# Order of the work ahead of the attention heads, two sums of the rotary embedding on TensorE, and key transfers issued from two queues

## The chip, the cores and the metric

The kernel runs on the eight cores of one Trainium2 chip. Every core works alone: no data passes between cores. The metric is the device time of the slowest core in microseconds (us), the median over runs. The trace is of one execution, read on core 3, the slowest.

## What is computed

`x` is (2, 1024, 128) in float32. One block is a half-weighted feed-forward part, attention, and the same feed-forward part again:

```python
x = x + 0.5 * ffn(layernorm(x))      # xk, xr: mu * x + (1 - mu) * x_prev
x = x + attn(layernorm(x))           # 16 heads of 64, rotary q and k, causal softmax
x = x + 0.5 * ffn(layernorm(x))
# ffn: sigmoid(xr @ Wr.T) * (relu(xk @ Wk.T)**2 @ Wv.T)
# rotary: q * cos + rotate(q) * sin, rotate swaps neighbours (-x2, x1)
```

## The kernel before

Four cores share a batch entry. Each computes the first feed-forward part and the keys for all 1024 tokens, and queries for its own 256 tokens, which with one halo row per block of 128 make NQ = 264 columns. Semaphores order the engines, and each engine takes its list strictly as written.

**Ahead of the heads.** The first feed-forward part runs in three groups of tokens (0 is the 8 halo rows, 1 and 2 are 512 tokens each). GpSimd computes `rstd` (L387), VectorE normalizes (L598), TensorE transposes (L813), ScalarE copies out of PSUM. GpSimd also prepares the value weights (L405), whose products with the output weights TensorE forms (L864), and the second parts `weight_rests` (L413) of the query and key weights. Every number that goes into a float32r matmul is split into a rounded head (a ScalarE copy) and a rest (a subtraction); for the tokens that is L513 and L658.

**Rotary units.** Heads come in four quads of four. A quad has three units: the queries (264 columns), and the keys in two halves of 512. A unit is two projections (`project`, L894, three matmuls each), four products with the cosine and sine tables on VectorE (`products`, L678), two sums (GpSimd, L438), two heads (ScalarE `round_unit`, L531) and two rests (GpSimd, L442). Unit (0, 2), the last of quad 0, has its sums and rests on VectorE (`rotate_quickly`, L689 and L693). `products` of the last unit of quad 1 stand between the maximum and `reduce_max` of head 0. The units of quads 2 and 3 run inside the head loop, at h = 1, 2, 3 and 5, 6, 7; the query unit comes first.

**Stacks.** SyncE alone issues all transfers. `stack_queries(g)` waits for the query rests, stores four heads to a scratch in HBM (L320), waits until they have landed, and loads them back (L329 to L331). `stack_keys(h)` issues four transfers to `KS` (L348) and two to `KB` (L351), 128 KB each. Its order is: queries of quad 0, keys of heads 0 to 3, the tokens' own round trip through HBM (L361 to L365), queries of quad 1, keys 4 to 7, and so on.

**A head.** `first_scores` (L908, the mask at L918) multiply `KS` by `QS`. ScalarE starts the maximum (`begin_max`, L540), VectorE goes on (`maximum`, L707), TensorE transposes it (L945), VectorE reduces (L712), TensorE makes rows (`max_rows`, L951), VectorE writes them into `QB` (`shift_rows`, L724). `second_scores` (L929) add the shift, ScalarE takes exponentials (L549), TensorE weighs the tokens (L966) and projects out (L983). In the loop TensorE's order is second scores of h, first scores of h + 1 (part 2), first scores of h + 2 (part 0), the maximum of h + 1, first scores of h + 2 (part 1), so the keys of head h + 2 are needed in the middle of step h. After the loop the last feed-forward part follows.

## Time and profile before

| | us |
|---|---|
| median of 3 runs (185.59 to 187.44) | 185.67 |
| profiled execution | 186.06 |
| its span on core 3, the slowest (others 181.7 to 183.8) | 184.3 |
| TensorE busy, share of the span | 143.9, 78% |
| VectorE busy | 124.5, 68% |
| GpSimd busy | 67.6, 37% |
| ScalarE busy | 61.8, 34% |
| the chain that ended last | TensorE 49%, DMA 14%, SyncE's queue 14%, VectorE 9%, GpSimd 6% |

The execution's time is 1.8 us more than the span of its slowest core. Busy time of TensorE is by modelled ends of pipelined matmuls. A float32 matmul leaves two records, a float32r matmul one.

### The profile page before, as it was taken

The page shows a single profiled execution, that of the slowest core. Times are in us where ns is not written, and L with a number is a line of the kernel's source. Part 1 is how long each engine was busy: PE and PEld are TensorE (multiplying, and loading weights), DVE is VectorE, ACT ScalarE, POOL GpSimd, SP SyncE. Part 2 cuts the span into 40 slices and gives each one's busy share as a digit, 9 for nine tenths or more (in the row PEclk, how much of TensorE's full clock was granted, in tenths as well). Part 3 has the DMA queues.
Part 4 walks back from the last instruction along what each step waited for, and adds up shares of the span by engine and source line. Part 5 has one row for each costly group of instructions (what it writes and reads, how often), then busy time and mean ns, then how long its engine had stood idle before and what let it go on. Part 6 is the DMA issues. An engine that isn't in the chain of part 4 may idle for free.

```text
span 184.3 us, 2970 instructions; the slowest of 8 cores (181.7 to 184.3 us)
## 1 busy us (share of the span) xinstructions
PE 143.9 (78%) x981; PEld 127.4 (69%) x981; DVE 124.5 (68%) x347; ACT 61.8 (34%) x139; POOL 67.6 (37%) x81
## 2 busy tenths in 40 slices
PE   0069985129609488998999999999999999997291
PEld 0055774018407486987999999999999999986181
DVE  0779817667997785468896889987666767533402
ACT  3046324111221455042355333366243342261001
POOL 3540398413948809030948324488000000000200
PEclk9999999555985855599999999999999999999758
DMA  4999940000469995399974999957769500000001
GB/s 92 202 196 192 371 157 2 0 0 0 119 152 245 214 206 126 94 231 239 222 167 130 239 241 219 215 128 169 173 146 203 114 4 0 0 0 4 0 0 29
DMA packets 12834, 24.15 MB, mean 131 GB/s; under 512 B 2728, under 2 KB 8979, under 8 KB 12435
## 3 DMA queue, kind: packets, MB, share of 16 engines
q1 hardware_dynamic: 12819, 23.96, 55.4%
q8 instruction: 8, 0.13, 0.3%
q14 instruction: 7, 0.06, 0.1%
HBM read 8.93 MB, written 2.43 MB: 62 GB/s over the span
## 4 chain that ended last, share of the span: by engine, by line
PE 49%; DMA 14%; SPq 14%; DVE 9%; POOL 6%; issue 5%; ACT 1%; POOLq 0%; DVEq 0%
PE PS L966 18%; DMA bv<-in_bv 8%; PE PS L983 6%; SPq L348 6%; PE PS L929 6%; PE PS L908 5%; PE PS L894 4%; DMA KS<-parts_k 3%; PE PS L945 3%; SPq L351 3%; DVE rt L678 2%; POOL parts_k L405 2%; DMA q_scratch<-parts_q 2%; DVE rt L689 2%; PE PS L951 2%
## 5 line engine op out<-in xcount | busy, mean ns | idle before, releaser
L966 PE MATMUL PS<-early,XN 128*128 128x264 f32 (+7 forms) x256 | 46.4, 317 | 0.0
L707 DVE TENSOR_TENSOR early<-PS,early 128x231 f32<-128x231 f32 (+6 forms) x112 | 32.8, 293 | 12.3 <-PE PS L918 7.8
L966 PEld LDWEIGHTS PS<-early,XN 128*128 128x128 f32 x256 | 38.1, 194 | 2.0
L438 POOL TENSOR_TENSOR rt<-rt 128x512 f32<-128x512 f32 (+1 forms) x22 | 23.3, 1081 | 20.9 <-DVE rt L678 20.9
L908 PE MATMUL PS<-QS,KS 128*128 128x264 f32 (+7 forms) x128 | 27.9, 323 | 0.6 <-DMA KS<-parts_k 0.6
L549 ACT ACTIVATE early<-PS 128x496 f32<-128x496 f32 (+1 forms) x48 | 21.0, 502 | 17.0 <-PE PS L929 17.0
L678 DVE SCALAR_TENSOR_TENSOR rt<-PS,b_all,rope_k 128x512 f32<-128x512 f32 x32 | 22.2, 743 | 2.0 <-PE PS L894 1.8
L908 PEld LDWEIGHTS PS<-QS,KS 128*128 128x128 f32 x128 | 21.4, 209 | 1.6 <-DMA KS<-parts_k 0.8
L894 PE MATMUL PS<-xs,ws 128*128 128x512 f32 x48 | 17.5, 503 | 5.1 <-DVE rt L678 5.1
L442 POOL TENSOR_TENSOR parts_k<-rt,parts_k 128x512 f32<-128x512 f32 x14 | 18.0, 1304 | 7.1 <-ACT parts_k L531 7.1
L540 ACT ACTIVATE early<-PS 128x264 f32<-128x264 f32 x16 | 6.2, 390 | 38.2 <-PE PS L918 38.2
L929 PE MATMUL PS<-QB,KB 96*128 96x264 f32 (+7 forms) x128 | 18.7, 292 | 0.2 <-DVE QB L724 0.2
L813 PE MATMUL PS<-ident,XN 128*128 128x128 f32 (+2 forms) x18 | 4.5, 383 | 18.1 <-DVE XN L598 18.1
L929 PEld LDWEIGHTS PS<-QB,KB 96*128 96x128 f32 x128 | 17.3, 209 | 0.4 <-issue 0.3
L894 PEld LDWEIGHTS PS<-xs,ws 128*128 128x128 f32 x48 | 10.9, 246 | 7.8 <-DVE rt L678 5.8
L813 PEld LDWEIGHTS PS<-ident,XN 128*128 128x128 f32 (+2 forms) x18 | 2.9, 194 | 19.1 <-DVE XN L598 12.0
L457 POOL TENSOR_TENSOR var_eps<-mv,eps 88x3 f32<-88x3 f32 x1 | 0.2, 189 | 43.1 <-DVE mv L785 43.1
L712 DVE TENSOR_REDUCE neg_max<-PS 88x3 f32<-88x384 f32 x16 | 8.8, 553 | 9.2 <-PE PS L945 9.2
L983 PE MATMUL PS<-VO,Y 128*88 128x130 f32 x96 | 14.0, 283 | 0.8 <-ACT Y L556 0.5
L739 DVE SCALAR_TENSOR_TENSOR XQ<-PS,recip,XQ 88x128 f32<-88x128 f32 x48 | 13.8, 340 | 1.0 <-POOL XQ L453 0.5
L598 DVE TENSOR_SCALAR XN<-X,mv,rstd 128x128 f32<-128x128 f32 (+2 forms) x18 | 9.5, 668 | 6.6 <-POOL rstd L387 6.5
L983 PEld LDWEIGHTS PS<-VO,Y 128*88 128x88 f32 x96 | 10.9, 158 | 1.3 <-issue 0.6
(100 smaller groups left out, 200.5 us busy)
## 6 DMA issues: line engine op xcount, KB each, us to landing
KS<-parts_k SPq DMA_DIRECT2D x64, 128.0 KB, 3.0
KB<-parts_k SPq DMA_DIRECT2D x32, 128.0 KB, 2.7
q_scratch<-parts_q SPq DMA_DIRECT2D x16, 132.0 KB, 2.4
QS<-q_scratch SPq DMA_DIRECT2D x8, 264.0 KB, 4.5
rope_k<-in_rope_k SPq DMA_DIRECT2D x1, 2048.0 KB, 18.9
QB<-q_scratch SPq DMA_DIRECT2D x4, 264.0 KB, 5.2
rt<-in_w SPq DMA_DIRECT2D x1, 1024.0 KB, 7.4
rope_q<-in_rope_q SPq DMA_DIRECT2D x1, 528.0 KB, 14.7
```

Source lines behind the costliest of these rows:

```text
L348: sp.dma_start(KS[HALF * a:HALF * (a + 1), slot, :].bitcast(F32), parts_k[rows, g % 2, a, :]).then_inc(k_loaded[slot], 16)
L438: pool.tensor_tensor(place[:, 2 * half, :], place[:, 2 * half, :], place[:, 3 - 2 * half, :], ALU.add).then_inc(sums_ready, 1)
L442: pool.tensor_tensor(unit_parts(g, u, 2 + half), place[:, 2 * half, :], unit_parts(g, u, half), ALU.subtract).then_inc(part_rests_ready, 1)
L549: act.activation(PT[:, h % 2, PART_START[part]:PART_START[part] + n], PS[:, bank_of(h, part), 0:n], ACT.Exp).then_inc(exps_ready, 1)
L678: dve.scalar_tensor_tensor(out=rt[:, n % 2, 2 * half + k, cols], in0=PS[:, fill_bank(fill), cols], scalar=b_all[:, g, what:what + 1], in1= ...
L707: dve.tensor_tensor(place, PS[:, bank_of(h, part), start:start + cols_of(b)], place, ALU.max).then_inc(max_steps, 1)
L739: dve.scalar_tensor_tensor(out=XQ[:, t, :], in0=bank[:, t, 0:E], scalar=recip[:, h % 2, t:t + 1], in1=XQ[:, t, :], op0=ALU.mult, op1=ALU.a ...
L894: done = pe.matmul(place, weights[:, a, :], tokens[:, b, :], start=(n == 0), stop=(n == 2))
L908: pe.matmul(bank[:, start:start + cols_of(b) + extra(b)], KS[:, slot, b * P:(b + 1) * P], QS[:, h % Q_RING, b * PITCH - extra(b):], start= ...
L929: done = pe.matmul(bank[:, start:start + cols_of(b) + extra(b)], KB[:, slot, b * P:(b + 1) * P], QB[:, h % Q_RING, b * PITCH - extra(b):], ...
L966: done = pe.matmul(PS[:, Y_BANK, b * PITCH:NQ], XN[:, b, :], PT[:, h % 2, col:col + cols_of(b)], start=(b == 0), stop=(b == PARTS[2][-1][0]))
L983: done = pe.matmul(PS[0:QT, out_bank(h), t * OUT_PITCH:(t + 1) * OUT_PITCH], Y[:, h % 2, t * QT:(t + 1) * QT], VO[:, h, :], start=True, st ...
```

## The change

SyncE loads the biases and tables later and in pieces, the output weights after them. GpSimd makes all weight rests first and the value weights in four parts around the last normalization. The first key half is unit 0 and the queries are unit 1. The sums of the units (0, queries) and (0, 2) are made by TensorE: it multiplies the products by the identity (float32) and accumulates in PSUM; ScalarE takes the heads and VectorE the rests out of PSUM. The value products are spread between these matmuls. The tokens' round trip goes first on SyncE. The queries of quad 0 are loaded in two pairs. Head 0's two heads' stacks and its `KB` are issued by ScalarE, and of every later head the two `KB` transfers; SyncE issues the rest. `stack_queries(1)` stands after the keys of head 2, where it stood after those of head 3. ScalarE rounds unit (1, queries) after the exponentials of head 0, where it did so before `begin_max(0)`. `QB` and `KB` hold the shift rows at partition 64 (before: 0), the ones come by a transfer in place of a VectorE memset (L623), and the first feed-forward part writes its halves into PSUM. The diff, cut:

```diff
-UNIT_Q = 0
+UNIT_Q = 1
...
-QUICK_UNIT = (0, 2)
+SUMMED_UNITS = [(0, UNIT_Q), (0, 2)]
+SUM_BANKS = ((3, 4), (0, 1))
+VO_BANKS = (2, 3, 4, 2)
...
             sp.dma_start(w_raw, w_in).then_inc(weights_loaded, 16)
-            sp.dma_start(b_all[:, :, :], b_in).then_inc(weights_loaded, 16)
-            for n, source in enumerate((wv_in, wo_in)):
-                sp.dma_start(wvo[:, n, :, :], source).then_inc(value_weights_loaded, 16)
+            sp.dma_start(wv, wv_in).then_inc(value_weights_loaded, 16)
             sp.dma_start(bv[:, :], bv_in).then_inc(value_weights_loaded, 16)
-            sp.dma_start(rope_q[:, :, :], rope_q_in).then_inc(tables_loaded, 16)
-            sp.dma_start(rope_k[:, :, :], rope_k_in).then_inc(tables_loaded, 16)
+            sp.dma_start(b_all[:, :, :], b_in).then_inc(biases_loaded, 16)
+            sp.dma_start(rope_k[:, :, 0:CHUNK], rope_k_in[:, :, 0:CHUNK]).then_inc(key_table_loaded[0], 16)
+            sp.dma_start(rope_q[:, :, :], rope_q_in).then_inc(query_table_loaded, 16)
+            sp.dma_start(rope_k[:, :, CHUNK:S], rope_k_in[:, :, CHUNK:S]).then_inc(key_table_loaded[1], 16)
+            sp.dma_start(wo, wo_in).then_inc(value_weights_loaded, 16)
...
+            sp.wait_ge(keys_ones_set, 1)
+            sp.dma_start(KB[DK:DK + QTILES, :, :].bitcast(F32), ones[:, :].unsqueeze(1).to_broadcast([QTILES, K_RING, S])
+                         ).then_inc(ones_loaded, 16)
...
+                for a in stacks:
+                    if h == 0 and a == 0:
+                        sp.wait_ge(pe_heads_ready, 4)
+                    elif h == 0 and a == 2:
+                        sp.wait_ge(part_rests_ready, 2 * pool_units(0, 0))
+                        sp.wait_ge(pe_rests_ready, 3)
+                    elif h == 0 and a == 3:
+                        sp.wait_ge(pe_rests_ready, 4)
...
+            sp.wait_ge(pe_rests_ready, 2)
+            for h in range(QUAD):
+                store_query(0, h, first_pair_stored if h < 2 else q_stored)
+            sp.wait_ge(first_pair_stored, 32)
+            load_queries(0, 0, 2, first_pair_loaded)
+            stack_keys(0, (2, 3))
+            sp.wait_ge(q_stored, q_stores(1))
+            load_queries(0, 2, QUAD, q_loaded[0])
             for g in range(QUADS):
-                stack_queries(g)
                 for h in range(QUAD * g, QUAD * (g + 1)):
-                    stack_keys(h)
...
+                    if h:
+                        stack_keys(h, range(4))
+                    if h in (2, 2 * QUAD - 1, 3 * QUAD - 1):
+                        stack_queries(g + 1)
...
+                heads = slice(QUAD * quad, QUAD * (quad + 1))
+                pool.tensor_tensor(wv[:, heads, :], wv[:, heads, :],
+                                   wv_first[:, heads].unsqueeze(2).to_broadcast([DK, QUAD, E]),
+                                   ALU.subtract).then_inc(value_weights_ready, 1)
...
+            for g in range(QUADS):
+                weight_rests(g)
             norm_scale(1, 0, GROUP_TILES[0], rows_of(1, GROUP_TILES[0][0]))
             norm_scale(1, 1, GROUP_TILES[1], rows_of(1, GROUP_TILES[1][0]))
-            weight_rests(1)
-            weight_rests(2)
+            pool.wait_ge(normalized, 5)
+            pool.wait_ge(value_weights_loaded, 48)
+            pool.tensor_copy(wv_first[:, :], wv[:, :, 0]).then_inc(value_weights_ready, 1)
+            pool.wait_ge(value_weights_ready, 1)
+            value_weights(0)
+            value_weights(1)
             norm_scale(1, 2, GROUP_TILES[2], rows_of(1, GROUP_TILES[2][0]))
-            weight_rests(3)
+            pool.wait_ge(normalized, 6)
+            value_weights(2)
+            value_weights(3)
+            pool.wait_ge(value_weights_ready, 1 + QUADS)
+            pool.tensor_copy(wv[:, :, 0], bv[:, :]).then_inc(value_weights_ready, 1)
...
+            act.wait_ge(weights_loaded, 16)
+            for g in range(QUADS):
+                act.activation(ws[:, 0, g, :], w_raw[:, g * 4 * P:(g + 1) * 4 * P],
+                               ACT.Copy).then_inc(weight_heads_ready, 1)
...
+            def round_summed(k):
+                (g, u), cols = SUMMED_UNITS[k], slice(0, unit_cols(SUMMED_UNITS[k][1]))
+                for half in range(2):
+                    act.wait_ge(pe_sums_ready, 2 * k + half + 1)
+                    act.activation(unit_parts(g, u, half).bitcast(F32R), PS[:, SUM_BANKS[k][half], cols],
+                                   ACT.Copy).then_inc(pe_heads_ready, 1)
+            def copy_vo(g):
+                act.wait_ge(vo_summed, g + 1)
+                act.activation(VO[:, QUAD * g:QUAD * (g + 1), 0:E],
+                               PS[:, VO_BANKS[g], :].rearrange("p (h e) -> p h e", e=E), ACT.Copy).then_inc(vo_ready, 1)
...
+            def stack_heads(h, to_ks):
+                g, slot = h // QUAD, h % K_RING
+                rows = slice(HALF * (h % QUAD), HALF * (h % QUAD + 1))
+                if h == 0:
+                    act.wait_ge(pe_heads_ready, 4)
+                elif h >= QUAD:
+                    act.wait_ge(part_heads_ready, pool_heads(g, UNITS - 1, 1))
+                if h >= K_RING:
+                    act.wait_ge(shifted, score_no(h - K_RING, 3))
+                for a in range(2):
+                    if to_ks:
+                        act.dma_start(KS[HALF * a:HALF * (a + 1), slot, :].bitcast(F32),
+                                      parts_k[rows, g % 2, a, :]).then_inc(k_loaded[slot], 16)
+                for a in range(2):
+                    act.dma_start(KB[HALF * a:HALF * (a + 1), slot, :].bitcast(F32),
+                                  parts_k[rows, g % 2, a, :]).then_inc(kb_loaded[slot], 16)
             def begin_max(h):
...
-            for unit in FIRST_UNITS[:-2]:
-                round_unit(*unit)
+            round_unit(0, 0)
+            round_summed(0)
+            copy_vo(0)
+            act.wait_ge(part_rests_ready, 2)
+            round_summed(1)
+            stack_heads(0, True)
+            for g in range(1, QUADS):
+                copy_vo(g)
+            stack_heads(1, False)
             begin_max(0)
-            round_unit(*FIRST_UNITS[-2])
+            stack_heads(2, False)
+            round_unit(1, 0)
             begin_max(1)
+            stack_heads(3, False)
...
-                    round_unit(*FIRST_UNITS[-1])
+                    round_unit(1, UNIT_Q)
+                    round_unit(1, 2)
...
                     copy_weighted(h - 1)
+                    if h + 3 < H:
+                        stack_heads(h + 3, False)
...
+            def split_summed(k):
...
+                    dve.wait_ge(pe_heads_ready, 2 * k + half + 1)
+                    dve.tensor_tensor(unit_parts(g, u, 2 + half), PS[:, SUM_BANKS[k][half], cols],
+                                      unit_parts(g, u, half), ALU.subtract).then_inc(pe_rests_ready, 1)
+            split_tokens(0)
+            split_tokens(1)
+            normalize(1, 2, *group(1, 2), X, XN)
+            products(0, 0, 0)
+            split_tokens(2)
+            products(0, 0, 1)
+            products(0, UNIT_Q, 0)
+            products(0, UNIT_Q, 1)
+            products(0, 2, 0)
+            split_summed(0)
+            products(0, 2, 1)
+            split_summed(1)
...
-            for unit in FIRST_UNITS[:-1]:
+            for unit in FIRST_UNITS[UNITS:-1]:
                 for half in range(2):
                     products(*unit, half)
-                if unit == QUICK_UNIT:
-                    rotate_quickly()
...
+            reduce_max(0)
+            maximum(1, 0)
+            shift_rows(0)
             products(*FIRST_UNITS[-1], 0)
-            reduce_max(0)
-            shift_rows(0)
-            maximum(1, 0)
             maximum(1, 1)
             products(*FIRST_UNITS[-1], 1)
...
+            def value_products(g):
+                if g == 0:
+                    pe.wait_ge(value_weights_ready, 2 + QUADS)
+                    pe.wait_ge(query_rests_ready, 3)
+                elif g < 3:
+                    pe.wait_ge(pe_rests_ready, g)
+                else:
+                    pe.wait_ge(vo_ready, 1)
+                for k in range(QUAD):
+                    h = QUAD * g + k
...
+            def begin_sums(k):
...
+                    pe.wait_ge(products_ready, 4 * n + 1 + a)
+                    pe.matmul(PS[:, SUM_BANKS[k][a], cols], ident[:, :], products_place(n)[:, a, cols],
+                              start=True, stop=False)
+            def end_sums(k):
...
+                    pe.wait_ge(products_ready, 4 * n + 3 + a)
+                    pe.matmul(PS[:, SUM_BANKS[k][a], cols], ident[:, :], products_place(n)[:, 3 - a, cols],
+                              start=False, stop=True).then_inc(pe_sums_ready, 1)
+            transpose_group(1, 0)
+            transpose_group(1, 1)
+            project(0, 0, 0)
+            transpose_group(1, 2)
+            project(0, 0, 1)
+            project(0, UNIT_Q, 0)
+            project(0, UNIT_Q, 1)
+            project(0, 2, 0)
+            begin_sums(0)
+            project(0, 2, 1)
+            end_sums(0)
+            value_products(0)
+            project(1, 0, 0)
+            begin_sums(1)
+            value_products(1)
+            end_sums(1)
+            value_products(2)
+            value_products(3)
+            project(1, 0, 1)
+            for unit in FIRST_UNITS[UNITS + 1:]:
...
             pe.wait_ge(mask_ready, 2)
-            pe.wait_ge(keys_ones_set, 1)
```

## Rows read from the trace of the kernel before

**Rows 1.** Page, part 2, the whole span in 40 slices of 4.6 us: the granted TensorE clock.
```profile
PEclk9999999555985855599999999999999999999758
```

**Rows 2.** Busy time by stretch: each engine's us and instructions, PEclk, DMA share, GB/s.
```profile
60.40:63.80 3.40, 1.41 (x16) 1.27 (x16) 2.75 (x9) 1.33 (x3) 3.40 (x3) 1.00 0.91 213
...
85.81:184.30 98.49, 89.26 (x699) 83.15 (x699) 64.46 (x204) 34.99 (x83) 26.29 (x25) 0.96 0.51 117
```

**Rows 3.** Chain that ended last, in order of time: start, length, engine, line.
```profile
101.44 0.82 PE PS L929 x8
...
107.81 0.82 PE PS L929 x8
```

**Rows 4.** Timeline of SyncE, 44 to 100 us: start, length, line, transfer, count.
```profile
47.13 1.78 SPq L320 DMA_DIRECT2D q_scratch<-parts_q  x4
...
50.78 0.65 SPq L329 DMA_DIRECT2D QS<-q_scratch  x1
...
53.75 2.44 SPq L348 DMA_DIRECT2D KS<-parts_k  x4
...
71.85 2.97 SPq L320 DMA_DIRECT2D q_scratch<-parts_q  x4
...
76.94 0.65 SPq L329 DMA_DIRECT2D QS<-q_scratch  x1
```

**Rows 5.** Timeline of all engines, 0 to 60 us: start, length, engine, line, operation.
```profile
15.81 2.19 ACT L486 ACTIVATE ws<-rt 128x512 fp32r<-128x512 f32 x4 [1.69 <-DMA b_all<-in_b]
...
21.34 1.02 PE L825 MATMUL PS<-early,ffn_w 128*128 128x512 f32 x2
...
21.66 3.94 POOL L405 TENSOR_TENSOR parts_k<-parts_k,wv_first 64x2048 f32<-64x2048 f32 x1
...
29.13 3.02 DVE L598 TENSOR_SCALAR XN<-X,mv,rstd 128x128 f32<-128x128 f32 x4 [0.92 <-POOL rstd L387]
...
38.29 1.12 PE L813 MATMUL PS<-ident,XN 128*128 128x128 f32 x4 [5.43 <-DVE XN L598]
...
41.30 1.66 PE L894 MATMUL PS<-xq,ws 128*128 128x264 f32 x6 [1.90 <-issue]
...
49.90 3.17 DVE L689 TENSOR_TENSOR rt<-rt 128x512 f32<-128x512 f32 x2
```

**Rows 6.** Groups by line and shape: count, busy us, mean ns, idle time before.
```profile
L678 DVE SCALAR_TENSOR_TENSOR rt<-PS,b_all,rope_k 128x512 f32<-128x512 f32 x32 | 22.2, 743 | 2.0 <-PE PS L894 1.8
...
L678 DVE SCALAR_TENSOR_TENSOR rt<-PS,b_all,rope_q 128x264 f32<-128x264 f32 x16 | 6.9, 487 | 2.9 <-PE PS L894 2.8
...
L442 POOL TENSOR_TENSOR parts_q<-rt,parts_q 128x264 f32<-128x264 f32 x8 | 5.8, 747 | 13.4 <-ACT parts_q L531 13.4
...
L413 POOL TENSOR_TENSOR ws<-rt,ws 128x512 fp32r<-128x512 f32 x4 | 5.0, 1261 | 0.0
```

**Rows 7.** Timeline of all engines, 48 to 73 us: start, length, engine, line, operation.
```profile
59.32 0.75 PE L908 MATMUL PS<-QS,KS 128*128 128x264 f32 x2
...
60.71 2.41 DVE L707 TENSOR_TENSOR early<-PS,early 128x231 f32<-128x231 f32 x7 [2.02 <-ACT early L540]
...
65.93 1.89 PE L929 MATMUL PS<-QB,KB 96*128 96x264 f32 x8
...
69.30 0.39 ACT L540 ACTIVATE early<-PS 128x264 f32<-128x264 f32 x1 [1.10 <-PE PS L918]
...
71.84 1.50 PE L929 MATMUL PS<-QB,KB 96*128 96x264 f32 x6
```

**Rows 8.** Timeline of all engines, 73 to 100 us, as rows 7.
```profile
78.18 0.50 PE L908 MATMUL PS<-QS,KS 128*128 128x264 f32 x2
...
80.59 1.06 PE L929 MATMUL PS<-QB,KB 96*128 96x264 f32 x8 [0.20 <-DVE QB L724]
...
85.81 0.49 PE L908 MATMUL PS<-QS,KS 128*128 128x264 f32 x2 [0.60 <-DMA KS<-parts_k]
...
88.49 1.07 PE L929 MATMUL PS<-QB,KB 96*128 96x264 f32 x8
```

More of the change, by code:

```diff
@@ L103, in pool_units @@
 def pool_units(quad, unit):
-    return unit_no(quad, unit) + 1 - ((quad, unit) > QUICK_UNIT)
+    return unit_no(quad, unit) + 1 - sum(1 for x in SUMMED_UNITS if x <= (quad, unit))
 def macaron(nc, x_in, halo_in, w_in, b_in, wv_in, wo_in, bv_in, bo_in, rope_k_in, rope_q_in, wr_t, wk_t, wv_t, mu_in,
@@ L277, in unit_parts, with tokens_of, products_place, pool_heads @@
                 return parts_q[:, part, :]
-            return parts_k[:, quad % 2, part, (unit - 1) * CHUNK:unit * CHUNK]
+            return parts_k[:, quad % 2, part, tokens_of(unit)]
+        def tokens_of(unit):
+            half = unit // 2
+            return slice(half * CHUNK, (half + 1) * CHUNK)
+        def products_place(n):
+            return parts_k[:, 0, :, CHUNK:S] if n == 0 else rt[:, (n + 1) % 2, :, :]
+        def pool_heads(quad, unit, half):
+            return 2 * pool_units(quad, unit) - 1 + half
+        def q_stores(quads):
+            return 16 * (QUAD * quads - 2)
         def query_columns(part, g):
@@ L445, in _ @@
             for unit in FIRST_UNITS:
-                if unit != QUICK_UNIT:
+                if unit not in SUMMED_UNITS:
                     rotate(*unit)
@@ L652, in _, with split_tokens @@
             update_residual(2)
-            normalize(1, 2, *group(1, 2), X, XN)
-            for g in range(3):
+            def split_tokens(g):
                 n = BLOCKS if g == 0 else CHUNK
@@ L672, in products @@
                     else:
-                        dve.wait_ge(part_rests_ready, 2 * pool_units(*before))
+                        dve.wait_ge(part_rests_ready, 2 * pool_units(*divmod(n - 2, UNITS)))
                 dve.wait_ge(filled, fill + 1)
                 what = half if u == UNIT_Q else 2 + half
-                table = rope_q[:, :, :] if u == UNIT_Q else rope_k[:, :, (u - 1) * CHUNK:u * CHUNK]
-                for k in range(2):
-                    dve.scalar_tensor_tensor(out=rt[:, n % 2, 2 * half + k, cols], in0=PS[:, fill_bank(fill), cols],
+                table = rope_q[:, :, :] if u == UNIT_Q else rope_k[:, :, tokens_of(u)]
@@ L855, in _ @@
             project_values(2)
-            pe.wait_ge(value_weights_ready, 3)
-            for g in range(QUADS):
-                if g >= 2:
-                    pe.wait_ge(vo_ready, g - 1)
-                for k in range(QUAD):
-                    h = QUAD * g + k
-                    done = pe.matmul(PS[:, 4 + g % 2, k * E:(k + 1) * E], wvo[:, 0, h, :], wvo[:, 1, h, :],
-                                     start=True, stop=True)
-                done.then_inc(vo_summed, 1)
-            for g in range(3):
-                transpose_group(1, g)
             def project(g, u, half, h=0):
```

188 lines of the change are left out of this document (94 added, 94 removed).

## Prediction

> **What bounds the kernel now.** I read the busy shares first, then busy time by stretch, then the chain that ended last, then the timelines of SyncE and of all engines around 20 to 90 us. From the first scores of head 4 on, TensorE is the bound: it is busy 89.3 of 98.5 us, the 9 us missing are mostly the last feed-forward part, and nothing in this change touches them [rows 2]. So the end moves with one event. I take the start of the second scores of head 3, 88.49 us [rows 8], as the mark: a head step after it is the same work in both kernels. Ahead of the mark three things count. Up to 59.3 us the work is a relay between engines in which each waits for another. From 53.75 to 85.81 SyncE hardly rests, and at 85.81 TensorE has waited 0.6 us for head 4's keys [rows 4, 8]. And the granted clock: it is at full speed around 46 to 53 us, falls by 55, is full for a short while near 60, and then stays at half until about 77 [rows 1]. In 60.4 to 63.8 TensorE was busy 1.41 of 3.4 us [rows 2], and the half clock followed.
>
> **Weight rests and value weights.** Before, GpSimd works 3.94 us on the value weights (L405, 21.66), then one weight rest, then the `rstd` on which the normalization at 29.13 waits [rows 5]. In the new kernel the four weight rests come first: 4 x 1.26 = 5.0 us [rows 6]. They can begin at about 18.0, because ScalarE's four copies (2.19 us) come after its first relus instead of at 15.81 [rows 5], so they end at 23.0. From the end of L413's first rest (25.6 + 1.3 + a little, 27.1) to 29.13 it took 2.0 us; so the normalization begins at 25.1. It took 3.02 us with GpSimd at work beside it [rows 5]; now GpSimd waits for it, and I take 2.1. It ends at 27.2 instead of 32.15: 5.0 us gained.
>
> **Second half of the tokens.** From 32.15 to the transposes at 38.29 it took 6.1 us [rows 5]: 33.3 in the new kernel. In between GpSimd must do half of the value weights (3.94 / 2 + 0.2 = 2.2 us), from 27.2 to 29.4, before the `rstd` that is due at about 29.9. That is hidden if the output weights, now behind the tables in the queue, have landed by 27.7. If they land at 29, up to 1.3 us are added. I take 0.3. From the transposes to the query projection it took 3.0 us (38.29 to 41.30) [rows 5]; the products of unit 0, which now stand in VectorE's list between the splits, fill its waits. So the query projection starts at 36.4 (before 41.30).
>
> **Sums on TensorE.** VectorE then has (0, 0, 1), both query halves and (0, 2, 0): 2 x 0.743 + 4 x 0.487 + 2 x 0.743 = 4.9 us [rows 6], to 41.3. A float32 matmul of 512 columns shows two records in 1.02 us at full clock [rows 5]; in a row I take 0.9, for 264 columns half of that, and twice as much at the half clock, at which this stretch begins; before, the full clock was back about 5 us after the projections began at 41.30 [rows 1, 5], and I take the same. The projections, the four sums of 264 columns and the third projection end at 42.8; ScalarE's heads and VectorE's rests (0.42 and 0.43 each) put the query rests at 43.8. Then VectorE makes (0, 2, 1), to 45.3, but TensorE has four value products, a projection, two sums of 512 and four value products ahead of the second pair: 0.9 + 0.9 + 1.8 + 0.9 = 4.5 us, then 1.8 for the pair: 49.1. With 0.63 and 0.69 for the last head and rest the keys are ready at 50.4. Taken away: two VectorE sums of 3.17 us in all [rows 5] and GpSimd's for the queries. Before, the same keys were ready at 54.5 (L689 ends at 53.07, then head and rest). Cost unknown: the sums might be hidden altogether (-1) or find the clock at half throughout (+2).
>
> **First scores.** After 50.4 VectorE makes four products of (1, 0) and two of the queries of quad 1, 4 x 0.743 + 2 x 0.487 = 3.9 us, and only then may TensorE write the last projection, 1.0 us, ahead of the first scores: 55.3. The keys of head 0 land a little earlier: SyncE's last issue for them ends at 51.0 and landing takes about 3.5. Before, they started at 59.32 [rows 7]: 4.0 us gained. ScalarE now issues eight transfers in front of `begin_max(0)`. If each costs what it does on SyncE, 2.44 / 4 = 0.61 us [rows 4], they end at 55.3, just in time; at 0.1 us nothing changes, at 1 us the maximum starts 3 us late.
>
> **Second scores of head 0.** From the first scores to the second it took 6.6 us (59.32 to 65.93) [rows 7]. One product (0.65) no longer stands before the reduction, while `maximum(1, 0)`, with its wait for `begin_max(1)`, now does (0.3): 6.3 us, so 61.6. Still 4.3 gained. Two products of unit (1, 2) then stand where one did; the second scores of head 1 start at 68.7 (before 71.84 [rows 7]), 3.1 gained.
>
> **Where it goes.** `stack_queries(1)` now stands in front of the keys of head 3. It waits for the rests of the quad 1 queries, and these wait for ScalarE's rounding, which now stands behind the exponentials of head 0 and `begin_max(2)`. That copy began 3.37 us after the second scores (65.93 to 69.30) [rows 7]; with the table load, which now stands later on ScalarE, I take 3.9 + 0.4: 65.9. The first head is there at 66.4, GpSimd's two rests take 2 x 0.747 [rows 6]: 67.9. SyncE, which has issued head 2's keys by 57.9, has waited 10 us. Its store and landing took 3.65 us (47.13 to 50.78) on quiet queues [rows 4] and 5.1 on busy ones; 71.5. From the first load of queries to the use of the keys behind it it took 8.9 us (76.94 to 85.81) [rows 4, 8] and at most 8.5 at the start (50.78 to 59.32); 80.2 us for the keys of head 3. TensorE asks for them at about 75.8: second scores of head 1 at 68.7, then what took 4.6 us at full clock in step 2 (80.59 to 85.2) [rows 8], plus 2.5 for the half clock. It stands for 4.4 us with nothing to do; behind `first_scores(3, 0)` in its list wait the maximum of head 2, the weighing and all else. `begin_max(3)` on ScalarE waits for it too, and behind that `copy_weighted(0)`.
>
> After such a gap the clock falls again. From `first_scores(3, 0)` to the second scores of head 2 it took 2.4 us (78.18 to 80.59) [rows 8], a step with a query unit takes 6.37 (101.44 to 107.81) [rows 3]: 8.8 at full clock, and I add 2.0 for half clock over a good part of the first step, as in the step from 71.84 to 80.59, 8.75 us for about 6.4 at full clock [rows 3, 7, 8]. The mark: 80.2 + 8.8 + 2.0 = 91.0, with the doubts above rounded down to 90.8, against 88.49: +2.3 us.
>
> **The head loop.** ScalarE issues two transfers in each step, 1.2 us of a step of 5.65 or more, after its last copy; at SyncE's price the exponentials of the next head start at most 0.4 us later, and the matmuls that use them come a microsecond later still. Nothing is added. Over 1 us each they would tell. The transfers themselves share the engines: 0.91 busy at 213 GB/s while SyncE alone issued [rows 2], so six transfers of 128 KB take 3.7 us a head whoever issues them. The Trainium skill (DMA: Bandwidth & Descriptors, "Issuing engines are not separate DMA queues") says that issues from several engines run on the same 16 engines and save the time of issuing alone. By that rule the keys of heads 1 to 3 take 11 us, by SyncE's own issue time (2.44 a head) 7.3 us; either fits before head 3 if the queries do not stand between, so the sum keeps its value.
>
> **The sum.** 186.06 + 2.3 = 188.4 for the profiled execution; it is 0.4 above the median, so 188.0 against 185.67.
>
> **Rivals.** (a) *The keys of head 3 hold TensorE, but the clock stays up, or the relay ahead is a microsecond or two quicker.* Then the mark is at 88 to 90: the gap removed gives 91.0 - 2.0 = 89.0, and earlier second scores of head 0 shift all behind it. 185 to 187.2. For it: the gap is short if TensorE asks late. Against: the half clock that followed the idle stretch at 60.4 to 63.8 [rows 1, 2].
> (b) *The keys of head 3 are not late; faster.* If the second scores of head 0 come by 58, or the rests by 63.5, nothing waits, and the 4 us won at the first scores stay, less 0.5: 182. The point from which it decides is keys landed by 76 in place of 80.2. For it: GpSimd's sums of those queries are done by 62. Against: the wait is in ScalarE's list, and the list is strict.
> (c) *ScalarE's issues or the output weights cost more*: 1 us for each issue delays `begin_max(0)` by 3 us, and the value weights 1.3: 190.5 to 192.
> (d) *The change does not do what it says*: the rests are ready no earlier than before because TensorE's sums run at half clock throughout. Then the first scores gain 2 in place of 4, and the mark slips by 2 more: 190.
>
> **Chances.** Forecast (mark 1.5 to 4 us late) 0.48; (a) 0.25; (b) 0.17; (c) and (d) 0.10 together. A range for 8 in 10 takes in a part of (b) and of (c): 182.8 to 190.4; the forecast's own is 187.0 to 189.8. About 1% is what a measurement of this kernel can tell from no change. Slower by over 1% (above 187.5): most of the forecast, 0.35, and 0.09 of (c) and (d), 0.44. Faster (below 183.8): (b) and a little of (a), 0.20. The rest, 0.36, is within.
>
> **What would show it.** Right: first scores of head 0 near 55.3; query rests of quad 1 near 68, after a wait of about 10 us of SyncE at the stores; TensorE's longest idle time of the head loop in front of `first_scores(3, 0)`, released by the transfer to `KS`, near 76 to 80; half clock after it; second scores of head 3 near 91. Wrong: the keys landing before TensorE asks, a ScalarE that rounds the queries before 63, or a stall inside the later head steps.

## The result, and the profile after

| | before | after |
|---|---|---|
| median of 4 runs each (us) | 185.79 (185.59 to 187.44) | 195.89 (195.34 to 201.01) |
| ratio, 95% interval | | 1.0513 (1.0434 to 1.0593) |
| profiled execution | 186.06 | 195.65 |
| span of the slowest core (cores) | 184.3 (core 3) | 193.5 (core 7; 190.7 to 193.5) |
| first scores of head 0 | 59.32 | 56.15 |
| second scores of head 3, the mark | 88.49 | 96.37 |
| second scores of head 4 | 95.53 | 104.68 |
| from there to the end of the span | 88.8 | 88.8 |

Slower by 5%, where 1.3% was forecast. Medians and ranges are of all runs, ratios of the fast ones alone: some executions, as the 201.01 us above, are some per cent longer, with a lower granted clock on one core or more. The last row says that from head 4 on the two kernels take the same time: 184.3 - 95.53 and 193.5 - 104.68 are both 88.8 us. All that changed the time lies ahead of it.

The page of the kernel after, parts 3, 5 and 6: ScalarE's queue, the first scores with their idle time, and the key transfers with the median time to landing.

```profile
q10 hardware_dynamic: 1632, 4.46, 10.2%
...
L1002 PE MATMUL PS<-QS,KS 128*128 128x264 f32 (+7 forms) x128 | 28.2, 327 | 7.0 <-DMA KS<-parts_k 7.0
...
KS<-parts_k SPq DMA_DIRECT2D x62, 128.0 KB, 4.7
KB<-parts_k ACTq DMA_DIRECT2D x32, 128.0 KB, 4.1
```

q10 is ScalarE's new queue: 4.46 MB. TensorE stands 7.0 us in front of first scores (L1002, L908 before), all of it for keys. Before, the keys landed 3.0 us (`KS`) and 2.7 us (`KB`) after their issue; now 4.7 and 4.1.

TensorE's timeline from 50 to 105 us, one line for each head: L1002 first scores, L1023 second scores (rows 7 and 8 answer to them).

```profile
56.15 0.39 PE L1002 MATMUL PS<-QS,KS 128*128 128x264 f32 x2
...
62.94 0.78 PE L1002 MATMUL PS<-QS,KS 128*128 128x264 f32 x2 [2.44 <-DMA KS<-parts_k]
...
65.33 1.89 PE L1023 MATMUL PS<-QB,KB 67*128 67x264 f32 x8 [0.64 <-DVE QB L825]
...
83.30 0.78 PE L1002 MATMUL PS<-QS,KS 128*128 128x264 f32 x2 [4.52 <-DMA KS<-parts_k]
...
86.78 1.90 PE L1023 MATMUL PS<-QB,KB 67*128 67x264 f32 x8
...
96.37 1.07 PE L1023 MATMUL PS<-QB,KB 67*128 67x264 f32 x8
...
104.68 1.07 PE L1023 MATMUL PS<-QB,KB 67*128 67x264 f32 x8
```

Two waits for keys, 2.44 us at head 1 and 4.52 us at head 3. Before, no core waited for keys at either of these heads, and none longer than 1.04 us at heads 0 to 4. Now all eight cores show both waits (2.44 to 2.83 and 3.20 to 4.52 us). The 3.2 us won at the first scores of head 0 are down to 0.6 at the second ones (65.33 against 65.93 [rows 7]); by the medians over the eight cores, 4.6 us are down to 1.6.

SyncE's timeline, 44 to 92 us: L343 query stores, L350 query loads, L384 keys.

```profile
44.40 1.77 SPq L343 DMA_DIRECT2D q_scratch<-parts_q  x4
...
55.02 6.36 SPq L384 DMA_DIRECT2D KS<-parts_k  x8
71.06 1.76 SPq L343 DMA_DIRECT2D q_scratch<-parts_q  x4
74.72 0.64 SPq L350 DMA_DIRECT2D QS<-q_scratch  x1
...
76.71 14.54 SPq L384 DMA_DIRECT2D KS<-parts_k  x20
```

SyncE is done with head 2's keys at 61.4 and stands until 71.06, when GpSimd's query rests come (L493, 69.60 to 71.04), since ScalarE rounds these queries only at 69.09. Only at 76.71 does it issue the keys of head 3.

### The profile page after: what moved, and what is told of

The parts are those of the page before. It is cut to its first block, busy times and chain, and to the rows that moved or that the text cites. A ratio compares the mean times of both kernels' runs of the same rounds, so it can differ in the third digit from the quotient of the medians.

```text
span 193.5 us, 3021 instructions; the slowest of 8 cores (190.7 to 193.5 us)
## 1 busy us (share of the span) xinstructions
PE 153.8 (79%) x997; PEld 133.4 (69%) x997; DVE 113.8 (59%) x346; ACT 61.2 (32%) x139; POOL 63.4 (33%) x80
## 3 DMA queue, kind: packets, MB, share of 16 engines
q10 hardware_dynamic: 1632, 4.46, 10.2%
## 4 chain that ended last, share of the span: by engine, by line
PE 57%; DMA 16%; SPq 10%; DVE 6%; POOL 4%; issue 3%; ACT 2%; POOLq 0%; ACTq 0%; DVEq 0%
PE PS L1060 18%; DMA parts_k<-in_wo 10%; PE PS L1023 7%; PE PS L1002 7%; PE PS L1078 6%; PE PS L985 6%; DMA KS<-parts_k 5%; SPq L384 3%; PE PS L1039 2%; PE PS L1102 2%; PE PS L1045 2%; PE PS L1111 1%; PE PS L1012 1%; POOL parts_k L493 1%; DMA q_scratch<-parts_q 1%
## 5 line engine op out<-in xcount | busy, mean ns | idle before, releaser
L1060 PE MATMUL PS<-early,XN 128*128 128x264 f32 (+7 forms) x256 | 48.3, 325 | 0.0
L1060 PEld LDWEIGHTS PS<-early,XN 128*128 128x128 f32 x256 | 39.9, 201 | 2.3
L1002 PE MATMUL PS<-QS,KS 128*128 128x264 f32 (+7 forms) x128 | 28.2, 327 | 7.0 <-DMA KS<-parts_k 7.0
L1002 PEld LDWEIGHTS PS<-QS,KS 128*128 128x128 f32 x128 | 21.9, 212 | 8.0 <-DMA KS<-parts_k 7.6
L489 POOL TENSOR_TENSOR rt<-rt 128x512 f32<-128x512 f32 (+1 forms) x18 | 19.4, 1096 | 19.1 <-DVE rt L773 19.1
L493 POOL TENSOR_TENSOR parts_k<-rt,parts_k 128x512 f32<-128x512 f32 x12 | 15.1, 1275 | 24.1 <-ACT parts_k L576 24.1
L773 DVE SCALAR_TENSOR_TENSOR rt<-PS,b_all,rope_k 128x512 f32<-128x512 f32 x28 | 19.7, 744 | 3.4 <-PE PS L985 3.3
L985 PE MATMUL PS<-xs,ws 128*128 128x512 f32 x48 | 18.3, 501 | 3.8 <-DVE xs L746 2.6
L617 ACT ACTIVATE early<-PS 128x264 f32<-128x264 f32 x16 | 6.3, 392 | 45.5 <-PE PS L1012 45.5
L1023 PE MATMUL PS<-QB,KB 67*128 67x264 f32 (+7 forms) x128 | 19.6, 300 | 0.6 <-DVE QB L825 0.6
L1023 PEld LDWEIGHTS PS<-QB,KB 67*128 67x128 f32 x128 | 18.1, 217 | 0.8 <-issue 0.7
L840 DVE SCALAR_TENSOR_TENSOR XQ<-PS,recip,XQ 88x128 f32<-88x128 f32 x48 | 13.8, 341 | 2.3 <-POOL XQ L504 1.8
L985 PEld LDWEIGHTS PS<-xs,ws 128*128 128x128 f32 x48 | 9.6, 227 | 6.1 <-issue 2.8
L1039 PE MATMUL PS<-ident,early 128*88 128x128 f32 x48 | 9.2, 307 | 3.1 <-DVE early L810 3.1
```

The costliest lines, as they stand in the source:

```text
L489: pool.tensor_tensor(place[:, 2 * half, :], place[:, 2 * half, :], place[:, 3 - 2 * half, :], ALU.add).then_inc(sums_ready, 1)
L493: pool.tensor_tensor(unit_parts(g, u, 2 + half), place[:, 2 * half, :], unit_parts(g, u, half), ALU.subtract).then_inc(part_rests_ready, 1)
L773: dve.scalar_tensor_tensor(out=products_place(n)[:, 2 * half + k, cols], in0=PS[:, fill_bank(fill), cols], scalar=b_all[:, g, what:what + ...
L840: dve.scalar_tensor_tensor(out=XQ[:, t, :], in0=bank[:, t, 0:E], scalar=recip[:, h % 2, t:t + 1], in1=XQ[:, t, :], op0=ALU.mult, op1=ALU.a ...
L985: done = pe.matmul(place, weights[:, a, :], tokens[:, b, :], start=(n == 0), stop=(n == 2))
L1002: pe.matmul(bank[:, start:start + cols_of(b) + extra(b)], KS[:, slot, b * P:(b + 1) * P], QS[:, h % Q_RING, b * PITCH - extra(b):], start= ...
```

## The experiments

One core's events carry some luck: the first scores of head 0 lie up to 3 us apart among the eight cores of one kernel (53.21 to 56.15 in the kernel after). So below, the rows show the slowest core of each kernel, lengths are read within one core, and where two kernels' events are compared, the medians over the eight cores stand beside them. Each kernel's ratio is to the kernel before, run on the same chip. Beside the four kernels that change only the order or the issuing engine of the kernel after, its median was 186.74 us. Beside the other four, on another chip, it was 187.57: the two made from the kernel before, the early bias addition and the sums on VectorE. For these four the ratio says more than the microseconds.

**The queries of quad 1 behind the keys of head 3.** From the kernel after:

```diff
-                    if h in (2, 2 * QUAD - 1, 3 * QUAD - 1):
+                    if h in (QUAD - 1, 2 * QUAD - 1, 3 * QUAD - 1):
                         stack_queries(g + 1)
```

> The changed kernel with one line other: SyncE issues the queries of quad 1 after the keys of head 3, as before the change, instead of after those of head 2. Theory 1 (the wait of SyncE's list for the query rests holds up head 3's keys): TensorE no longer stands 4.5 us in front of the first scores of head 3; they begin near 79 instead of 83.3, the clock comes back earlier, and the profiled execution takes 187 to 189 us. Theory 2 (the transfers share the engines with the KB transfers that ScalarE issues early, and this makes the keys late): the gap of 2.4 us in front of the first scores of head 1 stays, and so does most of the loss, 193 to 196 us.

Measured: 188.91 us, ratio 1.0114 (1.0067 to 1.0161). TensorE's timeline, the first scores of heads 1 and 3 and the second ones of heads 2 and 3:

```profile
63.37 0.78 PE L1002 MATMUL PS<-QS,KS 128*128 128x264 f32 x2 [2.81 <-DMA KS<-parts_k]
...
80.20 0.50 PE L1002 MATMUL PS<-QS,KS 128*128 128x264 f32 x2
...
82.61 1.06 PE L1023 MATMUL PS<-QB,KB 67*128 67x264 f32 x8 [0.21 <-DVE QB L825]
...
88.98 1.07 PE L1023 MATMUL PS<-QB,KB 67*128 67x264 f32 x8
```

Busy time in the stretch from there to the mark; the column before the last two is the granted clock:

```profile
80.20:89.00 8.80, 8.53 (x76) 8.02 (x75) 7.05 (x20) 3.82 (x9) 3.59 (x3) 1.00 1.05 224
```

The wait at head 3 is gone, and with it 7.4 us at the mark (96.37 to 88.98; 7.3 by the medians). It was only 4.5 us long, and the first scores of head 3 come just 3.1 us earlier, since TensorE asks for them later here. The larger part is the clock: from the first scores of head 3 to the mark it takes 8.78 us here, at full clock, and 13.07 after (83.30 to 96.37). The wait at head 1 is untouched.

**ScalarE rounds the queries of quad 1 earlier,** ahead of `begin_max(1)`, with SyncE's order as in the kernel after:

```diff
             round_unit(1, 0)
+            round_unit(1, UNIT_Q)
             begin_max(1)
...
                 if h == 0:
-                    round_unit(1, UNIT_Q)
                     round_unit(1, 2)
```

> The changed kernel with ScalarE rounding the queries of quad 1 right after unit (1, 0), ahead of begin_max(1), instead of after the exponentials of head 0; SyncE's order as in the change. Theory 1: the query rests are ready near 64.5 instead of 71, the keys of head 3 land near 77, before TensorE asks for them, and the execution takes 187 to 190 us. If the wait came from busy transfer engines rather than from ScalarE's list: the rests come earlier, but the keys of head 3 land after 81 all the same, 193 us or more.

Measured: 190.27 us, ratio 1.0098 (1.0004 to 1.0192); its profiled execution was its quickest, 187.13. ScalarE's timeline and SyncE's, one line each:

```profile
61.50 0.42 ACT L576 ACTIVATE parts_q<-rt 128x264 fp32r<-128x264 f32 x1 [2.86 <-POOL rt L489]
```

```profile
63.52 2.15 SPq L343 DMA_DIRECT2D q_scratch<-parts_q  x4
```

The stores begin at 63.52 instead of 71.06, the keys of head 3 are there when TensorE asks at 79.03, no core waits for them, and the ratio is as good as with the queries behind, though only two of its four runs were fast and its interval is wide. So it is not SyncE's order by itself that costs, but that order together with a late rounding. The forecast's chain (rounding behind the exponentials of head 0, then rests, stores and loads, then keys) is what made TensorE stand.

**The queries ahead of head 3's keys, in the kernel before.**

```diff
             for g in range(QUADS):
-                stack_queries(g)
+                if g != 1:
+                    stack_queries(g)
                 for h in range(QUAD * g, QUAD * (g + 1)):
                     stack_keys(h)
+                    if h == 2:
+                        stack_queries(1)
```

> The kernel before with one part of the change: SyncE issues the queries of quad 1 after the keys of head 2 instead of after those of head 3. Theory: the place in SyncE's list costs little by itself, because here the query rests are ready at 59.0 us, before SyncE comes to them at 64.9; only together with ScalarE's late rounding does it hold the keys of head 3. So no wait of SyncE for GpSimd, first scores of head 3 at most 1.5 us later than 78.2, and 185.5 to 187.5 us. If the place alone did the harm: 189 us or more.

Measured: 186.58 us, ratio 0.9973 (0.9939 to 1.0007). SyncE's timeline:

```profile
65.43 2.04 SPq L320 DMA_DIRECT2D q_scratch<-parts_q  x4
...
71.33 2.47 SPq L348 DMA_DIRECT2D KS<-parts_k  x4
```

It comes to the stores at 65.43 and need not wait: in the kernel before ScalarE rounds these queries in front of head 0's exponentials. Three of the eight cores wait 0.9 to 1.5 us for head 3's keys, but the first scores of head 3 are only 0.3 us later by the medians (78.00 against 77.72). The same order in SyncE's list costs nothing that the ratio shows there, which says the same as the run before this one from the other side.

**All keys but head 0's from SyncE again.** From the kernel after; the queries stay in front of head 3's keys:

```diff
                                  parts_k[rows, g % 2, a, :]).then_inc(k_loaded[slot], 16)
+                if h:
+                    for a in range(2):
+                        sp.dma_start(KB[HALF * a:HALF * (a + 1), slot, :].bitcast(F32),
+                                     parts_k[rows, g % 2, a, :]).then_inc(kb_loaded[slot], 16)
...
-            stack_heads(1, False)
             begin_max(0)
-            stack_heads(2, False)
             round_unit(1, 0)
             begin_max(1)
-            stack_heads(3, False)
...
-                    if h + 3 < H:
-                        stack_heads(h + 3, False)
```

> The changed kernel with the two KB transfers of heads 1 to 15 issued by SyncE behind the KS transfers of their head, as before the change; ScalarE issues only head 0's four. Theory 2: the keys of head 1 land near 60.5, TensorE doesn't wait for them, the second scores of head 0 begin near 62.5 instead of 65.3, and all that follows, the wait for the keys of head 3 included, comes 2.5 to 3 us earlier: 192.5 to 193.5 us. Theory 1 alone: 195 to 196 us, since SyncE's wait for the query rests is untouched.

Measured: 192.68 us, ratio 1.0321 (1.0261 to 1.0382). TensorE's timeline on core 2, the slowest:

```profile
54.48 0.47 PE L1001 MATMUL PS<-QS,KS 128*128 128x264 f32 x2
...
59.05 0.78 PE L1001 MATMUL PS<-QS,KS 128*128 128x264 f32 x2
...
61.44 1.89 PE L1022 MATMUL PS<-QB,KB 67*128 67x264 f32 x8 [0.64 <-DVE QB L824]
...
79.90 0.78 PE L1001 MATMUL PS<-QS,KS 128*128 128x264 f32 x2 [4.22 <-DMA KS<-parts_k]
...
93.52 0.66 PE L1022 MATMUL PS<-QB,KB 67*128 67x264 f32 x4
```

On this core the wait at head 1 is gone (0.24 to 0.58 us are left on the others) and the second scores of head 0 are at 61.44, the 61.6 of the prediction; the wait at head 3 stays. By the median over the cores, the second scores of head 0 are at 61.03 against 63.22 after. SyncE's timeline in the same kernel:

```profile
53.66 2.52 SPq L384 DMA_DIRECT2D KS<-parts_k  x4
56.22 1.23 SPq L388 DMA_DIRECT2D KB<-parts_k  x2
```

SyncE issues a key transfer in 0.63 us (2.52 / 4); while ScalarE issued too, it took 0.80 (6.36 / 8). For the four of head 1 that is 0.7 us of the delay. Busy time by stretch in the kernel after, columns as rows 2:

```profile
50.80:55.00 4.20, 3.43 (x24) 2.92 (x23) 3.93 (x7) 0.87 (x3) 0.43 (x1) 1.00 0.72 143
55.00:61.40 6.40, 3.34 (x23) 2.33 (x21) 3.71 (x11) 2.26 (x5) 4.62 (x5) 0.85 1.06 240
```

From 55.0 to 61.4 the engines are full at 240 GB/s. ScalarE sends the `KB` of heads 1 and 2 between and ahead of the `KS` of head 1: 4 x 131 KB at 240 GB/s is 2.2 us, an estimate, enough for the other 1.5 of the 2.2 us by which the second scores of head 0 moved. The run takes away ScalarE's issues and its early bytes together, so how the 2.2 us divide between them is argued, not shown. The Trainium skill (DMA: Bandwidth & Descriptors, "Issuing engines are not separate DMA queues") says that transfers run on the same 16 engines and interleave whoever started them; the trace agrees with that, with `KS` landing in 3.9 us here and 4.7 after. What ScalarE's queue does here is to let what nobody needs yet past what TensorE needs next.

**`KB` of every head from ScalarE, in the kernel before.** In short:

```diff
-                for a in range(2):
-                    sp.dma_start(KB[AUX + HALF * a:AUX + HALF * (a + 1), slot, :].bitcast(F32),
-                                 parts_k[rows, g % 2, a, :]).then_inc(kb_loaded[slot], 16)
...
+                for a in range(2):
+                    act.dma_start(KB[AUX + HALF * a:AUX + HALF * (a + 1), slot, :].bitcast(F32),
+                                  parts_k[rows, g % 2, a, :]).then_inc(kb_loaded[slot], 16)
...
+                    if h + 3 < H:
+                        stack_heads(h + 3)
```

> The kernel before with one part of the change: ScalarE issues the two KB transfers of every head, SyncE the four KS transfers. If the shared engines matter: KB of heads 0 to 2 now runs beside KS of heads 0 and 1, so the first scores of head 0 or 1 begin 1 to 2.5 us later than 59.3 or 63.5, and the execution takes 186.5 to 188.5 us. If issuing on SyncE was the limit: everything behind it on SyncE comes 1.2 us a head earlier, head 4's keys are no longer waited for, and it takes 185 to 186 us.

Measured: 188.14 us, ratio 1.0036 (0.9997 to 1.0074). SyncE's timeline, then TensorE's for heads 0 and 4:

```profile
54.41 13.57 SPq L348 DMA_DIRECT2D KS<-parts_k  x16
```

```profile
61.15 0.75 PE L923 MATMUL PS<-QS,KS 128*128 128x264 f32 x2 [0.98 <-DMA KS<-parts_k]
...
88.58 0.50 PE L923 MATMUL PS<-QS,KS 128*128 128x264 f32 x2 [1.57 <-DMA KS<-parts_k]
```

Sixteen issues in 13.57 us are 0.85 each, against 2.44 / 4 = 0.61 [rows 4]. SyncE has a third less to issue and each issue takes 40% longer. So the second queue bought nothing in the kernel before either: head 4's keys are still waited for, 1.57 us against 0.60. The traces show a loss, of the kind expected if the shared engines matter. All eight cores wait 0.8 to 2.4 us for head 0's keys, where before two waited (0.44 and 0.76), and by the medians the first scores of head 0 come at 60.04 against 58.52 and the mark at 88.78 against 87.25, 1.5 us later. Those are one execution of each kernel; the interval of the ratio still takes in no change.

**Both: queries behind head 3's keys, and keys from SyncE.**

> Both edits together: queries of quad 1 behind the keys of head 3, and the KB transfers of heads 1 to 15 on SyncE. If the two causes add up and are the whole loss: no wait longer than a microsecond in the head loop and the gain of 3 to 4 us at the first scores of head 0 is kept, 183 to 185 us. If the loss comes from elsewhere (sums on TensorE, PSUM, rows 64 to 66 of the stacks): over 188 us.

Measured: 185.78 us, ratio 0.9944 (0.9895 to 0.9993), 0.8 us above the expected range. If the two edits act independently, the ratio should be 1.0114 x 1.0321 / 1.0513 = 0.993, close to what was measured. Together they give back the whole loss against the kernel before. But where are the 3 to 4 us won before the first scores? On its slowest core:

```profile
56.40 0.39 PE L1001 MATMUL PS<-QS,KS 128*128 128x264 f32 x2
...
60.97 0.78 PE L1001 MATMUL PS<-QS,KS 128*128 128x264 f32 x2 [0.23 <-DMA KS<-parts_k]
...
86.40 1.07 PE L1022 MATMUL PS<-QB,KB 67*128 67x264 f32 x8
...
94.70 1.07 PE L1022 MATMUL PS<-QB,KB 67*128 67x264 f32 x8
```

The mark is 2.1 us earlier than before (88.49 [rows 8]), the second scores of head 4 only 0.8 (95.53); by the medians, 3.2 and 1.9. The step between takes 8.30 us; before it took 7.04. That is a third loss, and it stands in the kernel after as well. There, the timelines of GpSimd and of VectorE, 93 to 106 us (L504 adds the bias to the tokens, L840 adds head 0's output to them):

```profile
95.31 2.51 POOL L493 TENSOR_TENSOR parts_k<-rt,parts_k 128x512 f32<-128x512 f32 x2 [13.37 <-ACT parts_k L576]
97.79 0.99 POOL L504 TENSOR_TENSOR XQ<-XQ,bo 88x384 f32<-88x384 f32 x1
```

```profile
98.89 0.86 DVE L840 SCALAR_TENSOR_TENSOR XQ<-PS,recip,XQ 88x128 f32<-88x128 f32 x3 [1.75 <-POOL XQ L504]
```

VectorE waits 1.75 us for a bias addition that GpSimd could have made long before: it stands in its list behind the key rests, which waited 13.37 us for ScalarE. In the kernel with both edits VectorE waits 1.76 us there; in the kernel before, where the shorter query rests stood in that place, 0.51.

**The bias addition in front of the head loop's rotations,** added to the kernel with both:

```diff
+            pool.wait_ge(xq_loaded, 16)
+            pool.tensor_tensor(XQ[:, :, :], XQ[:, :, :], bo[:, :].unsqueeze(1).to_broadcast([QT, QTILES, E]),
+                               ALU.add).then_inc(xq_ready, 1)
             for h in range(H):
                 if h - 1 in UNIT_AT:
                     rotate(*UNIT_AT[h - 1])
-                if h == 2:
-                    pool.wait_ge(xq_loaded, 16)
...
```

> The kernel of both edits (queries of quad 1 behind the keys of head 3, KB of heads 1 to 15 on SyncE) and the addition of the output bias to the residual on GpSimd moved ahead of the rotations of the head loop. In the kernel of both edits step 3 (second scores of head 3 to those of head 4) takes 8.3 us where the kernel before takes 7.0. Theory: VectorE's first output addition waits for GpSimd's bias addition, which stands behind the rests of a key unit where a shorter query unit stood; then step 3 takes 7.0 us again, and the execution 184.0 to 184.8 us. Rival (ScalarE's or the transfers' work makes step 3 long): it stays at 8.3 us and 185.5 us or more.

Measured: 184.01 us, ratio 0.9853 (0.9794 to 0.9911). GpSimd's timeline, then TensorE's:

```profile
75.52 1.00 POOL L504 TENSOR_TENSOR XQ<-XQ,bo 88x384 f32<-88x384 f32 x1
```

```profile
88.10 1.07 PE L1021 MATMUL PS<-QB,KB 67*128 67x264 f32 x8
...
95.16 1.07 PE L1021 MATMUL PS<-QB,KB 67*128 67x264 f32 x8
```

The step is 7.06 us again: 1.24 us less than 8.30. The ratio's fall of 0.9% is 1.7 us, but the two intervals overlap; the size is better read from the step.

**The sums of unit (0, 2) on VectorE,** in SBUF, added to the kernel with both (the bias addition is late again; the queries' sums stay on TensorE):

```diff
+                if k == 1:
+                    for half in range(2):
+                        dve.wait_ge(products_ready, 4 * n + 4)
+                        place = products_place(n)[:, 2 * half, cols]
+                        dve.tensor_tensor(place, place, products_place(n)[:, 3 - 2 * half, cols],
+                                          ALU.add).then_inc(pe_sums_ready, 1)
...
-            begin_sums(1)
             value_products(1)
-            end_sums(1)
```

> The kernel of both edits with the two sums of unit (0, 2), the keys' second half, on VectorE in SBUF (heads and rests then read SBUF too) instead of on TensorE in PSUM; the queries' sums stay on TensorE. If TensorE's sums are what makes the keys ready early: the rests end later than 51.8 us, by up to 1.5 us (two sums of 1.6 us each after the products at 46), and the execution is 1 us slower, near 187. If TensorE's queue is what they wait for (VectorE stood idle 4.4 us for them): the rests end at 49.5 to 51 us and the first scores of head 0 begin 0.5 to 2 us earlier; the execution is the same or up to 2 us faster, 184 to 185.7.

Measured: 182.55 us, ratio 0.9768 (0.9715 to 0.9820), the quickest kernel of the study. It gains 1.8%, some 3.3 us, over the kernel with both, where at most 2 us had been expected. By the medians over the cores, first scores and mark are 1.5 and 1.6 us earlier, by the profiled executions 3.6 (185.69 to 182.06); what makes up the other half stays open. VectorE's timeline in the kernel after, and then here (L783 and L792 rests, L787 the sums), with TensorE's first scores of head 0 here:

```profile
50.05 1.49 DVE L783 TENSOR_TENSOR parts_k<-PS,parts_k 128x512 f32<-128x512 f32 x2 [4.36 <-ACT parts_k L584]
```

```profile
43.90 1.29 DVE L787 TENSOR_TENSOR rt<-rt 128x512 f32<-128x512 f32 x2
45.36 1.29 DVE L792 TENSOR_TENSOR parts_k<-rt,parts_k 128x512 f32<-128x512 f32 x2 [0.16 <-ACT parts_k L590]
```

```profile
52.98 0.46 PE L1011 MATMUL PS<-QS,KS 128*128 128x264 f32 x2 [1.88 <-DMA KS<-parts_k]
```

In the kernel after VectorE idles 4.36 us while TensorE does value products and then the sums. Here it makes the two sums in 1.29 us, and the rests end at 46.65, where 49.5 to 51 had been expected. Only part of that reaches the first scores, since all eight cores now wait there for head 0's keys, 1.5 to 1.9 us.

Not tried: this kernel with the bias addition early (the sum of the two would be 1.2 us less, an estimate from the step above), and the output weights loaded earlier, for which GpSimd waits 4.89 us in the kernel after.

## Why the prediction was right and where it was wrong

**Weight rests and value weights: right in kind, the gain larger.** The normalization ends at 25.14 where 27.2 was forecast. VectorE's timeline:

```profile
24.03 1.11 DVE L687 TENSOR_SCALAR XN<-X,mv,rstd 128x128 f32<-128x128 f32 x4 [0.78 <-POOL rstd L433]
```

It begins 1.1 us earlier than forecast, since the weight rests could start at 17.01 and not at 18.0. It takes 1.11 us with GpSimd idle beside it; 3.02 before [rows 5], and I had taken 2.1.

**Second half of the tokens: the time right, by luck.** GpSimd's wait for the output weights took more than the 0.3 us I allowed, and so gave the early normalization back. GpSimd's timeline:

```profile
28.89 0.20 POOL L464 COPY wv_first<-parts_k 64x16 f32<-64x16 f32 x1 [4.89 <-DMA parts_k<-in_wo]
...
31.43 1.02 POOL L433 TENSOR_TENSOR rstd<-var_eps,neg_half 128x4 f32<-128x4 f32 x1
```

With the `rstd` at 31.43 in place of 29.9, the transposes of the second half still start at 33.65 and the query projection at 36.62, against 33.3 and 36.4, since the normalization behind the `rstd` was quick as well. Two errors cancelled here.

**Sums on TensorE: the times nearly right, the sign of the term wrong.** Query stores at 44.40 (43.8), keys ready at 51.54 (50.4), first scores at 56.15 (55.3). But I had booked the two VectorE sums, 3.17 us [rows 5], as taken away. In the old place, with GpSimd working beside them, they cost that; in the new order GpSimd is idle there and they cost 1.29, which is less than TensorE's detour. The early first scores come from the new order ahead, not from this part: with the sums of unit (0, 2) on VectorE they come 1.5 us earlier still. That covers the sums of unit (0, 2); no run moved those of the queries back.

**Second scores of head 0: wrong, the first step that failed.** The forecast was first scores plus 6.3 us; measured, 9.2 (56.15 to 65.33). First scores of head 1 stand ahead of head 0's maximum in TensorE's list, and head 1's keys came 2.44 us late. I followed the keys of heads 0 and 3 and gave those of head 1 no row at all. I had even reckoned with transfers that share the engines, but only for the sum of bytes up to head 3, not for which transfer is passed by which. "Nothing is added" held for ScalarE's issue time, not for the transfers. With the `KB` transfers back on SyncE the second scores come at 61.44 on the slowest core.

**Where it goes: the mechanism right, 3 us later.** SyncE waits 9.7 us for the rests of quad 1 (10 forecast), the round trip of the queries and the way to head 3's keys take 12.2 us (71.06 to 83.30; 12.3 forecast), and TensorE stands 4.52 us (4.4 forecast). But all is shifted, since ScalarE's rounding hangs on head 0's second scores: 83.30 against 80.2, 3.1 us.

**The half clock: wrong, mis-sized.** Busy time by stretch in the kernel after; the column before the last two is the granted clock:

```profile
75.00:78.78 3.78, 3.78 (x19) 3.04 (x18) 2.89 (x7) 0.34 (x2) 0.96 (x1) 0.80 0.71 162
78.78:83.30 4.52, 0.00 (x2) 0.00 (x1) 0.61 (x1) 0.00 (x0) 2.48 (x2) 1.00 1.07 233
83.30:85.50 2.20, 2.20 (x12) 2.09 (x12) 0.61 (x2) 0.39 (x1) 0.00 (x0) 0.50 1.04 238
85.50:88.50 3.00, 3.00 (x18) 2.98 (x17) 1.66 (x5) 1.32 (x3) 0.00 (x0) 0.50 1.05 246
88.50:92.00 3.50, 3.50 (x15) 3.20 (x16) 1.11 (x3) 0.55 (x2) 0.00 (x0) 0.50 0.82 193
92.00:96.40 4.40, 4.37 (x35) 4.20 (x34) 3.01 (x10) 1.75 (x4) 1.08 (x1) 0.82 0.10 20
```

The engine is idle for 4.52 us; when it works again it has the lower of its two levels (0.50, 1.2 GHz) until past 92, although it is busy the whole time. From the first scores of head 3 to the mark it took 13.07 us, against 8.78 at full clock in the first experiment: 4.3 us where I had added 2.0.

**"A head step after it is the same work in both kernels": wrong by one step.** The step behind the mark took 8.31 us in place of 7.04, for GpSimd's bias addition. The mark was set one head too early.

The sum: forecast +2.3 at the mark. The late keys of head 1 and what the relay ahead slipped add 3.1 at the keys of head 3, the clock 2.3, the bias addition 1.3: 9.0, against 193.5 - 184.3 = 9.2 measured. The sign and the place of the main stall were right. The size was not, since each of the three misses went the same way.

**The rivals.** Not (a), the clock did not stay up; not (b), the keys were late. Of (c), the output weights did cost what it feared, about 1.5 us at the `rstd`, but that was hidden. It also feared ScalarE's issues as ScalarE's time; `begin_max(0)` was not late by them (L617 at 56.63), it was their bytes that told. Not (d).

## What to carry to other kernels

A transfer moved to another engine's queue is moved in time, too: list, for each thing that TensorE asks for, the transfers that will be in flight ahead of it by then, whoever issued them, and do it for every head, not just for the one where the list was changed. When a wait shifts, follow every strict list once more behind it: the cheap operation that nobody waits for (a bias addition) may stand behind one that is now late. And price a stall of TensorE with what it works slowly afterwards: here a wait of 4.5 us, taken away, gave 7.4 us at the mark.

## What had not been expected of the hardware

- **VectorE's speed beside GpSimd.** A sum of two SBUF tiles of 512 columns took 0.65 us with GpSimd idle (1.29 x2 above); in the kernel before, 1.59 us (3.17 x2 [rows 5]), while GpSimd worked on its rests (49.56 to 52.51). The Trainium skill (SBUF — State Buffer, "SBUF: two separate sides") says that an operation of VectorE with two SBUF inputs and one of GpSimd that reads SBUF lock each other out of a shared pair of ports, each for the whole instruction; the two sums agree with it. Four normalizations, which read one tensor, took 1.11 us against 3.02, while GpSimd was idle and at work in turn. So where an operation is cheap depends on who works beside it, and its price can't be carried from the old place to the new one.
- **Issues take longer while two engines issue.** SyncE's issues of key transfers took 0.80 to 0.85 us in place of 0.61 to 0.63 while ScalarE issued too, and ScalarE's own took between 1.02 (2.04 x2 at 52.06) and 0.57 (1.14 x2 at 63.84).
- **The clock after a gap.** On core 7 of the kernel after, the granted clock was 0.50 from 60 to 76 us, 0.75 in the microsecond from 76, and full from 77 to 83: TensorE worked there at full clock until 78.78 and then stood 4.52 us. The clock fell when it worked again (0.66 in the microsecond from 83, 0.50 from 84 to 93), although it worked without a pause, and was full again from 94.
